# A four-layer graph network: node stages with interleaved bias adds, merges spread over a quad, x put into an accumulator

## The diff under test

Four edits. In the prologue the first accumulator (acc0) is filled with x and not with zeros, and node stage 1 reads four inputs and not five. In node stages 1 to 3 VectorE's moments are split in sums, statistics and the rest, and are put between pieces of the bias adds of the step two before; ScalarE copies the transposed block before it takes the square root. In the attention stage ScalarE widens a quad before it collects one. There VectorE's four merges, two spreads and the product become stages of their own, in the order merge, spread, merge, spread, merge, product, merge.

```diff
--- before.py
+++ after.py
@@ -266,7 +266,8 @@
             for k in range(ACCS):
                 act.dma_start(t[f"acc{k}"][NP:NP + P, :], zero[:, 0:D]).then_inc(zeroed, 16)
                 for n in range(STEPS):
-                    act.dma_start(by_step(t[f"acc{k}"][0:NP, :], n), zero[:, :].rearrange("p (b f) -> p b f", f=D)).then_inc(zeroed, 16)
+                    rows = by_step(a["x"], n) if k == 0 else zero[:, :].rearrange("p (b f) -> p b f", f=D)
+                    act.dma_start(by_step(t[f"acc{k}"][0:NP, :], n), rows).then_inc(zeroed, 16)
             act.wait_ge(lid_turned, 1)
             act.copy(turned_sb[:, :, :].rearrange("p g t -> p t g"), turn_ps[:, :].rearrange("p (t g) -> p t g", g=P)[:, :, 0:GROUPS]).then_inc(turned_out, 1)
             act.wait_ge(last_turned, 1)
@@ -561,7 +562,7 @@
 
 
 
-    ins = {1: [(t["x"], 0), (t["acc0"], 0), (t["acc1"], 0), (t["acc2"], 0), (t["acc3"], 0)], 2: [(t["ranked1"], D), (t["ranked1"], 2 * D)], 3: [(t["own2"], 0)], 4: []}[layer]
+    ins = {1: [(t["acc0"], 0), (t["acc1"], 0), (t["acc2"], 0), (t["acc3"], 0)], 2: [(t["ranked1"], D), (t["ranked1"], 2 * D)], 3: [(t["own2"], 0)], 4: []}[layer]
     cat = {1: 4 * D, 2: 4 * D, 3: 4 * D, 4: 0}[layer]
     own = {1: 2 * D, 2: 2 * D, 3: None, 4: None}[layer]
     stores = {1: [(t["a1"], 0, D)], 2: [(t["own2"], 2 * D, D)], 3: [], 4: []}[layer]
@@ -593,7 +594,7 @@
         agg_bufs = 1 if layer == 3 else 2
         if acc is not None:
             agg_ps = [m.ps(f"agg{i}", [P, 1024]) for i in range(agg_bufs)]
-        weights_in, own_added, shift_made = m.sem("weights_in"), m.sem("own_added"), m.sem("shift_made")
+        weights_in, own_added, shift_made, stats_made = m.sem("weights_in"), m.sem("own_added"), m.sem("shift_made"), m.sem("stats_made")
         in_landed = [m.sem("in_landed0"), m.sem("in_landed1")]
         out_landed = [m.sem("out_landed0"), m.sem("out_landed1")]
         to_landed = [m.sem("to_landed0"), m.sem("to_landed1")]
@@ -716,7 +717,7 @@
                     rows = act.activation(xh[:, h, b, :], xin[0][:, h, b, :], ACT.Identity, scale=inv[:, h, b:b + 1], bias=shift[:, h, b:b + 1])
                 rows.then_inc(xh_made, 1)
 
-            in_steps(act, [(root, 2), (copy_turned, 1), (scaled, 2)] if cat else [(root, 2), (scaled, 1)])
+            in_steps(act, [(copy_turned, 1), (root, 2), (scaled, 2)] if cat else [(root, 2), (scaled, 1)])
 
         @block.vector
         def _(v):
@@ -734,7 +735,7 @@
                 done += 1
                 v.wait_ge(dve, done)
 
-            def moments(n, h, k):
+            def sums(n, h, k):
                 if layer != 4:
                     v.wait_ge(in_landed[h], landed(k, loads))
                 y = xin[0][:, h, :, :]
@@ -761,9 +762,14 @@
                         v.wait_ge(agg_used, made(n))
                 if layer == 2:
                     after(v.scalar_tensor_tensor(y, z, 0.0, y, ALU.max, ALU.add))
+
+            def statistics(n, h, k):
                 for b in range(STEP):
-                    st = v.bn_stats(stats[:, b, :], y[:, b, :])
-                after(st)
+                    st = v.bn_stats(stats[:, b, :], xin[0][:, h, b, :])
+                st.then_inc(stats_made, 1)
+
+            def moments(n, h, k):
+                v.wait_ge(stats_made, made(n))
                 if n >= 2:
                     v.wait_ge(dev_made, free(n))
                 v.nop(nofuse=True)
@@ -778,18 +784,25 @@
                 after(v.reciprocal(inv[:, h, :], dev[:, h, :]))
                 v.scalar_tensor_tensor(shift[:, h, :], mv[:, h, :, 0], -1.0, inv[:, h, :], ALU.mult, ALU.mult).then_inc(shift_made, 1)
 
-            def add_bias(n, h, k):
-                if n >= 2:
-                    if stores:
-                        v.wait_ge(out_landed[h], landed_before(k, len(stores)))
-                    v.wait_ge(to_landed[h], landed_before(k, STEP))
-                for b in range(STEP):
-                    v.wait_ge(mm_made, STEP * n + b + 1)
-                    if kept < cat:
-                        v.tensor_tensor(tab[:, n * STEP + b, :], slot_of(n, b)[:, kept:cat], bias[:, kept:cat], ALU.add)
-                    v.tensor_tensor(res_out[:, h, b, :], slot_of(n, b)[:, 0:kept], bias[:, 0:kept], ALU.add).then_inc(mm_used, 1)
-
-            in_steps(v, [(moments, 2)] + ([(add_bias, 0), (shifts, 2)] if cat else [(shifts, 1)]))
+            def add_bias(first, end):
+
+                def add(n, h, k):
+                    if n >= 2 and first == 0:
+                        if stores:
+                            v.wait_ge(out_landed[h], landed_before(k, len(stores)))
+                        v.wait_ge(to_landed[h], landed_before(k, STEP))
+                    for b in range(first, end):
+                        v.wait_ge(mm_made, STEP * n + b + 1)
+                        if kept < cat:
+                            v.tensor_tensor(tab[:, n * STEP + b, :], slot_of(n, b)[:, kept:cat], bias[:, kept:cat], ALU.add)
+                        v.tensor_tensor(res_out[:, h, b, :], slot_of(n, b)[:, 0:kept], bias[:, 0:kept], ALU.add).then_inc(mm_used, 1)
+
+                return add
+
+            if cat:
+                in_steps(v, [(add_bias(0, 2), 0), (sums, 2), (add_bias(2, 4), 0), (statistics, 2), (add_bias(4, 6), 0), (moments, 2), (add_bias(6, STEP), 0), (shifts, 2)])
+            else:
+                in_steps(v, [(sums, 2), (statistics, 2), (moments, 2), (shifts, 1)])
 
 
 class Gathered:
@@ -1297,7 +1310,7 @@
                         act.wait_ge(copied, TILES * n + e)
                     act.copy(acc[:, :, bass.ds(at[c] + 1, P - 1)], red[:, :, c, 1:P]).then_inc(copied, 1)
 
-            pipelined(act, [(at_group(exps), 4), (collect, 6), (widen, 5), (at_group(copy_exps), 4), (at_group(fades), 5)])
+            pipelined(act, [(at_group(exps), 4), (widen, 5), (collect, 6), (at_group(copy_exps), 4), (at_group(fades), 5)])
 
         @block.vector
         def _(v):
@@ -1307,21 +1320,25 @@
             v.wait_ge(cleared, 3)
             v.wait_ge(consts_in, 16 * 2)
 
-            def spreads(n, h, k, j):
+            def spread_low(n, h, k, j):
                 q = QUADS * n + j
                 v.wait_ge(rel_in[j % 2], landed(2 * n + j // 2, 1))
                 if any_yet(free(q)):
                     v.wait_ge(q_made, free(q))
-                for half in range(2):
-                    ins = v.tensor_scalar(spread[:, j % 2, half, :], rel[:, j % 2, :], keep.iota[:, half:half + 1], None, ALU.is_equal)
-                ins.then_inc(spread_made, 1)
-
-            def scores(n, h, k, j):
+                v.tensor_scalar(spread[:, j % 2, 0, :], rel[:, j % 2, :], keep.iota[:, 0:1], None, ALU.is_equal)
+
+            def spread_high(n, h, k, j):
+                v.tensor_scalar(spread[:, j % 2, 1, :], rel[:, j % 2, :], keep.iota[:, 1:2], None, ALU.is_equal).then_inc(spread_made, 1)
+
+            def products(n, h, k, j):
                 q = QUADS * n + j
                 v.wait_ge(q_made, made(q))
                 v.wait_ge(g.rows_in[h][j], landed(k, QUAD))
                 prod = q_ps[j % 2][:, :].rearrange("p (t f) -> p t f", f=D)
                 v.tensor_tensor(prod, prod, g.rows[:, h, j * QUAD:(j + 1) * QUAD, 0:D], ALU.mult).then_inc(prod_made, 1)
+
+            def scores(n, h, k, j):
+                q = QUADS * n + j
                 if j == 0 and any_yet(free(n)):
                     v.wait_ge(score_turned, free(n))
                 v.wait_ge(prod_made, made(q))
@@ -1368,22 +1385,28 @@
                 rows = g.rows[:, h, j * QUAD:(j + 1) * QUAD, D:2 * D].rearrange("p t (a c) -> p t a c", c=HC)
                 v.tensor_tensor(val[:, j % 2, :].rearrange("p (t a c) -> p t a c", a=HEADS, c=HC), rows, of, ALU.mult).then_inc(val_made, 1)
 
-            def merge(n, h, k, j):
-                if j == 0:
-                    v.wait_ge(at_in[h], landed(k, 1))
-                    v.wait_ge(fade_made, made(n))
-                at = values_of_quad(nc, mybir.EngineType.DVE, at_sb[0:1, h, :], j, NP - 1)
-                for c in range(QUAD):
+            at_of_quad = {}
+
+            def merge(c):
+
+                def merge_one(n, h, k, j):
+                    if c == 0:
+                        if j == 0:
+                            v.wait_ge(at_in[h], landed(k, 1))
+                            v.wait_ge(fade_made, made(n))
+                        at_of_quad["at"] = values_of_quad(nc, mybir.EngineType.DVE, at_sb[0:1, h, :], j, NP - 1)
                     e = j * QUAD + c
                     before = TILES * n + e
                     v.wait_ge(first_made, before + 1)
                     if any_yet(before):
                         v.wait_ge(copied, before)
                         v.wait_ge(merged, before)
-                    own = acc[:, :, bass.ds(at[c], 1)].rearrange("p i o -> p (i o)")
+                    own = acc[:, :, bass.ds(at_of_quad["at"][c], 1)].rearrange("p i o -> p (i o)")
```

(6 more changed lines are left out.)

## What the kernel has to compute

```python
x = _layernorm(x + L0(x))  # hidden = x @ W.T + b;  segment_sum(edge_weight * hidden[src], dst)
x = _layernorm(x + L1(x))  # relu([x[row], x[col], dist] @ W_msg + b), summed by col; x @ W_res + relu([x, aggr] @ W_upd + b)
x = _layernorm(x + L2(x))  # 4-head attention over each node's incoming edges (segment softmax), + x @ Wr + br
x = _layernorm(x + L3(x))  # relation-typed messages, segment_max by dst, + x @ W_root + b

def _layernorm(x, axis=-1, eps=1e-05):
    m = jnp.mean(x, axis=axis, keepdims=True)
    v = jnp.var(x, axis=axis, keepdims=True)
    return (x - m) / jnp.sqrt(v + eps)
```

## Where the time went without the edit

| What | Value |
| --- | --- |
| Median of 3 runs | 10,159.15 us (10,153.86 to 10,162.07) |
| Profiled execution: time, span | 10,156.16 us, 10,154.4 us |
| Mean granted TensorE clock | 0.835 |
| Busy: GpSimd, TensorE, VectorE, ScalarE | 74%, 66%, 49%, 34% |
| Node stage 1, from first to last addition of its inputs | 3,325.8 to 3,491.7 us |
| Node stage 2, the same | 5,526.3 to 5,694.3 us |
| Attention stage, about | 5,715 to 7,810 us |
| Node stage 3, from first to last addition | 7,825.4 to 7,974.2 us |
| Node stage 4, the same | 10,010.4 to 10,113.2 us |

### Profiler output for the unedited kernel

How to read it: one execution, slowest core, us unless ns; L and a number is a source line. 1 busy time by engine, 2 the same in 40 slices (tenths; PEclk the granted TensorE clock), 3 DMA queues, 4 the chain that set the end, 5 groups by cost and what they waited for, 6 DMA issues and landing times. The chain is left out here.

```text
span 10154.4 us, 187362 instructions
## 1 busy us (share of the span) xinstructions
PE 6705.6 (66%) x44374; PEld 5816.4 (57%) x44374; DVE 4996.9 (49%) x10177; ACT 3427.6 (34%) x11766; POOL 7504.6 (74%) x6864
## 2 busy tenths in 40 slices
PE   1355555555554499999998677777777655555554
PEld 1244444444443288888886477777776455555554
DVE  3244444444443633333334688888776533333333
ACT  0122222222221244444443255555554233333333
POOL 4688888888888477777775577777775677777776
PEclk6677777777776799999999899999998877777777
DMA  6344444444444854444444466666665432222322
GB/s 195 76 53 55 53 55 53 55 55 53 55 53 49 257 138 133 131 133 133 131 133 128 148 183 182 183 182 180 180 179 148 153 81 81 81 79 81 81 78 77
DMA packets 1029034, 1150.38 MB, mean 113 GB/s; under 512 B 309753, under 2 KB 763324, under 8 KB 1028640
## 3 DMA queue, kind: packets, MB, share of 16 engines
q0 software_dynamic: 429632, 591.51, 29.7%
q1 hardware_dynamic: 547654, 531.76, 17.6%
q10 hardware_dynamic: 51648, 25.96, 0.9%
HBM read 820.56 MB, written 328.04 MB: 113 GB/s over the span
## 5 line engine op out<-in xcount | busy, mean ns | idle before, releaser
L436 POOL DMA_INDIRECT acc<-edge_sums,edge_ix x1568 | 2420.6, 1544 | 535.9 <-issue 300.4
L819 POOL DMA_INDIRECT edge_rows<-kv,edge_ix x1568 | 1531.0, 976 | 509.1 <-issue 440.5
L819 POOL DMA_INDIRECT edge_rows<-types,edge_ix x1568 | 1488.4, 949 | 491.3 <-issue 469.0
L819 POOL DMA_INDIRECT edge_rows<-a,edge_ix x1568 | 1479.8, 944 | 496.7 <-issue 461.2
L476 PE MATMUL edge_sum_psum<-edge_weighted,edge_equal 128*128 128x128 f32 x3136 | 517.7, 318 | 1347.0 <-ACT edge_weighted L492 1346.7
L476 PEld LDWEIGHTS edge_sum_psum<-edge_weighted,edge_equal 128*128 128x128 f32 x3136 | 470.8, 230 | 1362.7 <-issue 1362.2
L963 DVE TENSOR_TENSOR edge_spread<-edge_rel,edge_place_psum 128x512 f32<-128x512 bf16 x784 | 503.6, 684 | 1213.5 <-PE edge_msg_psum L907 1196.2
L465 PE MATMUL edge_row_psum<-edge_tab,edge_spread 128*128 x6272 | 931.1, 309 | 0.0
L465 PEld LDWEIGHTS edge_row_psum<-edge_tab,edge_spread 128*128 128x128 f32 x6272 | 853.0, 218 | 109.2 <-issue 109.2
L1036 PE MATMUL edge_in_psum<-keep_ident,edge_rows 128*128 128x128 f32 x1568 | 331.8, 348 | 841.4 <-DMA edge_rows<-types,edge_ix 837.4
L904 PEld LDWEIGHTS edge_msg_psum<-rows_tab,edge_spread 128*128 128x128 f32 x6272 | 773.1, 194 | 192.8 <-issue 192.8
(11 more groups left out here) (191 smaller groups left out, 13420.7 us busy)
## 6 DMA issues: line engine op xcount, KB each, us to landing
edge_rel<-rel SPq DMA_DIRECT2D x196, 512.0 KB
hot<-edge_hot SPq DMA_DIRECT2D x392, 256.0 KB
edge_hot<-hot SPq DMA_DIRECT2D x392, 256.0 KB
edge_rel<-rel SPq DMA_DIRECT2D x392, 128.0 KB
edge_far<-far SPq DMA_DIRECT2D x98, 512.0 KB
acc<-pro_zero ACTq DMA_DIRECT2D x56, 448.0 KB
acc<-edge_sums,edge_ix POOLq DMA_INDIRECT x1568
node_in<-acc SPq DMA_DIRECT2D x56, 448.0 KB
```

Source lines behind the costliest of these rows:

```text
L436: pool.indirect_dma_start(out=t[f"acc{e % ACCS}"][:, :], out_offset=bass.IndirectOffsetOnAxis(ap=ix[:, h, e:e + 1], axis=0), in_=sums[:, h ...
L819: pool.indirect_dma_start(out=self.rows[:, h, e, :], out_offset=None, in_=table[:, :], in_offset=bass.IndirectOffsetOnAxis(ap=self.ix[:, h ...
```

## Forecast, written ahead of the run

GpSimd was taken to bound the attention stage and VectorE the node stages. Gains of 42 (attention) + 22 + 18 + 13 (node stages 1 to 3) = 95 us, so 10,159 - 95 = 10,064 us, 8 in 10 between 10,015 and 10,115.

## Measured

New time over old: 0.9867, so faster.

The changed kernel takes 10,022.46 us, the median of 4 runs (10,018.57 to 10,024.26), beside 10,156.51 us for the kernel before; the ratio is 0.9867, with a 95% interval of 0.985 to 0.9884. The profiled execution took 10,021.64 us, its span is 10,019.9 us. So 134 us went, where 95 were forecast.

A forecast was written before the change was run, and what follows sets the result against it.

The forecast's parts named there:

- the bound: Attention stage: GpSimd, issuing 1,568 gathers, sets the pace, so only its own wait for VectorE can be won back.
- the mechanism: Attention stage: merges spread between other work remove most of VectorE's idle time, and GpSimd gives back its wait; 42 us counted.
- its wait for VectorE: Attention stage: GpSimd waits 38.4 us in 1,600 for VectorE's product, 48 us scaled to the stage; 42 counted as gain.
- the earlier widening: Attention stage: ScalarE widening sooner would bring a few more us, left out of the sum.
- 18 and 13 us: Node stages 2 and 3: gains from covering VectorE's 39.7 us matmul wait and its 33.0 us aggregate wait.
- TensorE's chain: Node stage 2: nearly as long as VectorE's work, so only 18 us counted of the 39.7 us wait for matmuls.
- 33.0 us wait for the aggregate: Node stage 3: VectorE's wait falls behind two bias adds; 13 us counted.
- 22 us forecast: Node stage 1: gain from one add and one load fewer per step, the adds 15 us of it.
- the 15 us of adds: Node stage 1: 56 adds of 1.09 us become 42, saving 15 us.
- the shorter wait for loads: Node stage 1: one of five loads dropped shortens some of VectorE's 32.0 us wait for them.
- The way to a slower end: Attention stage: merges ahead of spreads wait for ScalarE, 196 us over 392 quads, about 10,300 us; slower by over 0.2%: 0.08.

## Afterwards

### Why the prediction held, and which of its terms were mis-sized

The forecast was 10,064 us (10,015 to 10,115) and the time is 10,022 us: right in direction and in range, 42 us short in the sum. The measured gain of 134 us has three main parts. The attention stage gave 61 us: 43.2 while GpSimd gathers, of which 33.0 because the gathers themselves got shorter, and 17.9 in the drain, the work that is left behind the last gather. The order of the node stages gave some 54 in stages 2 and 3. The input taken out of node stage 1 gave 18.5, of which the new order there takes 7 back.

**In the attention stage the bound was right, the mechanism wrong, and the size luck.** The prediction let GpSimd set the pace and gave it back 42 us of its wait for VectorE (38.4 us in 1,600 us of the stage, 48 in all of it). The gathers did get 43.2 us shorter, and with ScalarE's order alone put back it is still 42, so VectorE's new order did it. But the wait was not there to be had. Of the 114 pauses that make up the 38.4 us, 111 last 0.303 to 0.306 us, and 1,119 of the 1,129 other pauses are as short (up to 0.312 us). So GpSimd stands that long before a gather in any case, and only 3.6 of the 38.4 us lie above 0.305. Two gathers of the kernel before, with the pause before each in brackets:

```profile
6403.76 0.95 POOL L819 DMA_INDIRECT edge_rows<-kv,edge_ix  x1 [0.30 <-issue]
6405.01 0.95 POOL L819 DMA_INDIRECT edge_rows<-kv,edge_ix  x1 [0.30 <-DVE edge_val L1369]
```

Over all 1,568 gathers GpSimd's idle time fell only from 509.1 to 498.9 us; its busy time fell from 1,531.0 to 1,498.0. The step that failed is that the wait was taken as time to win and a gather's own time as fixed. That 42 and 43.2 agree is luck.

A gather's own time depends on VectorE's spreads, the two comparisons of 128x512 elements that it makes for each quad. In the kernel before they run back to back, and of the 263 gathers that start while one of them runs 243 take 0.97 us or more, against a median of 0.946; of the other 1,305 it is 42. The new order puts a merge (the 0.22 us instruction that adds a tile's first segment to the table of sums) between the spreads, and it is 69 of 300: 68 of the 141 that start in the first spread, and 1 of the 159 that start in the second, where it was 112 of 127. What the gathers that start in a spread take above 0.946 us sums to 43.3 us before and 11.4 after, so nearly all of the 33 us lies there. Putting the pair together again and leaving the rest cost 20 us, all in the gathers' own time (1,498.0 to 1,517.9 us busy, idle 498.9 to 498.8). With all four merges back in a row, and the spreads so paired too, the busy time is 1,534.7 us. So VectorE's order accounts for all of the 33 us, and pairing the spreads for 20; what the other 13 hang on within that order no run takes apart. VectorE's idle time ahead of its merges is not it: with ScalarE's order alone put back it is 227.9 us in 1,600, more than the 213.1 of before, and the gathers are as short. The Trainium skill, in "SBUF — State Buffer", section "Who interferes with whom", says that VectorE in a two-port mode, which a tensor_scalar can enter, contends with GpSimd for a shared port pair, and that whichever issues second stands until the first is done. The trace agrees in that gathers are long beside the spreads, but not that a spread holds up every gather that starts in it (1 of 159); it shows neither the mode nor a port.

**The drain was not in the sum.** After the last gather nothing hides ScalarE. In the kernel before each quad's reduction waited there for a widening (ScalarE's copy of the quad's weights to full width) that was queued behind four collects (its copies of results to the table). With the widening ahead the drain is 28.7 us and not 46.6; with that order alone put back it is 45.9. The prediction said that the earlier widening was not counted; it is worth 17 us with the merges spread. Without them it costs: with the merges in a row and the widening first the gathers took 2,145.9 us, beside 2,024.9 with both orders as before, and the kernel 10,187.53 us. So the two edits are not additive. Widening first leaves VectorE a hole of about 2 us a group ahead of its product with the queries; why that costs only while the merges stand in a row stays open.

**Node stages 2 and 3 were counted at about half.** 18 and 13 us were forecast, 30.5 and 26.7 measured. Putting the order of VectorE and ScalarE back there returned 226.2 and 190.4 us, beside 228.4 and 191.0 before, so the order is the cause. The term that was mis-sized in stage 2 is TensorE's: the gain was capped because TensorE's chain was taken as nearly as long, at the durations of before. That chain is not fixed. In the old order TensorE fills its two slots, then stands 3.49 us in a step while VectorE does its sums and statistics, and its granted clock over the stage is 0.85 (0.86 with the order put back). In the new order VectorE comes back to the bias adds every two blocks, TensorE stands 1.69 and 0.69 us in a step, and its granted clock is 0.95 of its upper level, 2.4 GHz. Its busy time falls from 163.66 to 145.81 us for the same 566 instructions, so about 18 of the 30.5 us are busy time and the rest idle time. One step takes 11.0 us (142.5/13) and not 12.9 (168.0/13). How much of the busy time is the clock's is left open; no run holds the clock alone. In stage 3 the prediction had only VectorE's 33.0 us wait for the aggregate, of which 13 were counted. ScalarE's order was not in the sum and, with VectorE's new order in place, is the larger part: with only the square root put before the copy again stage 3 took 183.4 and not 164.3 us, since there the variances come after the transposed block and the copy waits for them. In stage 2 the same edit is worth nothing.

**Node stage 1 was counted too high.** 22 us forecast, 11.6 measured. With four inputs and the old order the stage takes 196.1 us, so the input is worth 214.6 - 196.1 = 18.5 us: the 15 us of adds as forecast, but hardly the shorter wait for loads, for VectorE still waits 29.7 us for its inputs there and 32.0 before. The new order costs the other 7. With it VectorE's first bias adds stand ahead of the sums and wait 34.2 us in all for the output buffer's store, and the sums behind them wait 6.4 us for inputs, so the waits for transfers are 40.6 us. That this is the cause is argued: with the square root first as well, the store is waited for only 5.7 us and matmuls 41.5, and the stage takes 208.0 us. The prediction took the interleaving as free in this stage.

**The way to a slower end did not come about.** The prediction feared that merges at the head of VectorE's turn would wait for ScalarE and cost half a microsecond a quad, 196 us. They do wait, 84.1 us in 1,600 for the first segments, but the wait does not reach GpSimd: of the 66 pauses put down to VectorE from 6,000 to 7,600 us none is longer than 0.31 us.

### What to carry to other kernels

Before a wait is counted as time to win, compare it with the pause that stands before the same instruction when it waits for nothing: here 38.4 us of waiting held 3.6 us. When a GpSimd stage is full, look at the spread of its instructions' own times, and at what VectorE runs as the long ones start. A better order can give more than the wait that is booked on one engine, when the engine that it waits for is itself stopped by the first: in node stage 2 both stand less, and TensorE's granted clock rose as well. Interleave where the limiting engine stands between two neighbours that it keeps waiting, stage by stage: the same order was worth 30 us in one node stage and cost 7 in another, where VectorE then waited 34.2 us for the store of its output buffers.

### What the runs showed of the hardware

In the attention stage GpSimd stands 0.303 to 0.312 us before nearly every gather (1,549 of 1,567 in the kernel before), whatever the pause is put down to, and a gather takes 0.946 us as a rule. Beside a bf16-to-f32 tensor_scalar of 128x512 on VectorE (0.48 us) it can take 1.0 to 1.2 us: 243 of the 263 that start within a back-to-back pair are long, but only 69 of 300 where an instruction of 0.22 us parts the two.

As a tensor_tensor with both operands in SBUF (0.68 us) the same comparison is worse, though parted in the same way: 316 of 384 gathers that start in one are long, up to 1.55 us, and the kernel takes 10,120.18 us. The Trainium skill ("SBUF — State Buffer", "Who interferes with whom") says that such a tensor_tensor contends with what GpSimd reads from SBUF, and infers that it leaves the making of descriptors alone. Here it does hold up a gather, a DMA that GpSimd issues and whose indices lie in SBUF; which step of the gather stands, no run shows. In the second edge stage, where the comparison's second operand is in PSUM, the mean gather is 0.944 us and the longest 0.986.
